# Attention sums as TensorE transposes, a larger share for GpSimd in a new order, and the fifth unit of weights decoded in the second turn

## The edit

The sums are marked as transposes (`is_transpose=True`), with the same accumulation over the key heads. GpSimd takes the low part of the second half of the attention weights, a second difference (unit 7), the two products of unit 2 besides those of units 0, 1, 4 and 5, and the low parts of all four turned rows; ScalarE therefore makes two passes over those weights, and a second copy of the first two turned rows. TensorE gets a step `keep_warm` of ten products with no use ahead of the first projection, and the order of the sums, the turning of x1 and the projections changes. `FIRST_UNITS` falls from 5 to 4: the fifth unit of weights is decoded in turn 1. The second unit's codes are loaded earlier, and it is decoded while the first half of the heads is worked on. The orders of all engines are written anew.

```diff
--- before.py
+++ after.py
@@ -371,11 +372,12 @@
                 load_weights(k)
+            load_unit(1)
             sp.dma_start(bv, bv_d.partition_broadcast(P)).then_inc(biases_loaded, 16)
             sp.dma_start(bo, bo_d.partition_broadcast(P)).then_inc(biases_loaded, 16)
             sp.dma_start(WO[:, :], wo_d).then_inc(wo_loaded, 16)
-            for u in range(1, ALL_UNITS):
+            for u in range(2, ALL_UNITS):
                 load_unit(u)
             for rt in range(TT):
@@ -392,6 +394,11 @@
+            def weights_low(k):
+                pool.wait_ge(wqkv_hi, KT + k + 1)
+                nc.gpsimd.tensor_tensor(wqkv[:, 1, 1, k, :], wraw[:, 1, k, :], wqkv[:, 1, 0, k, :],
+                                        ALU.subtract).then_inc(wqkv_lo_pool, 1)
+
             def rows_bias(rt):
@@ -401,6 +408,8 @@
                 x_low(k)
+            for k in range(KT):
+                weights_low(k)
             def product(n):
@@ -411,7 +420,8 @@
-                pool.wait_ge(pool_angles_ready, 1)
+                pool.wait_ge(pool_angles_ready, POOL_DIFFERENCES.index(u) + 1)
+                ge(pool, dif_used, u - 3)
                 to, of_queries, of_keys = difference_operands(u, pool_queries)
                 nc.gpsimd.tensor_tensor(to, of_queries, of_keys, ALU.subtract).then_inc(dif_ready_pool, 1)
@@ -422,9 +432,9 @@
-                pool.wait_ge(ot_kept, rt - TT // 2 + 1)
+                pool.wait_ge(ot_kept, rt + 1)
                 nc.gpsimd.tensor_tensor(ot[:, rt % 2, 1, :], ot32[:, rt % 2, :], ot[:, rt % 2, 0, :],
-                                        ALU.subtract).then_inc(ot_lo_pool, 1)
+                                        ALU.subtract).then_inc(ot_lo, 1)
             steps = {"wo_low": wo_low, "turned_low": turned_low, "rows_bias": rows_bias, "product": product, "dif": difference}
@@ -437,6 +447,12 @@
+            def second_weights_high(k):
+                act.wait_ge(wraw_loaded[1][k], 16)
+                nc.scalar.activation(wraw[:, 1, k, :], wraw[:, 1, k, :], ACT.Copy, scale=W_SCALE).then_inc(wraw_scaled, 1)
+                act.wait_ge(wraw_scaled, k + 1)
+                nc.scalar.activation(wqkv[:, 1, 0, k, :], wraw[:, 1, k, :], ACT.Copy).then_inc(wqkv_hi, 1)
+
             def square(k):
@@ -477,9 +493,8 @@
                 ge(act, att_ready, rt - 1)
-                nc.scalar.activation(ot[:, rt % 2, 0, :], row_bank[rt], ACT.Copy, scale=O_SCALE).then_inc(ot_hi, 1)
-                if rt >= TT // 2:
-                    nc.scalar.activation(ot32[:, rt % 2, :], row_bank[rt], ACT.Copy, scale=O_SCALE).then_inc(ot_kept, 1)
+                nc.scalar.activation(ot[:, rt % 2, 0, :], row_bank[rt], ACT.Copy, scale=O_SCALE)
+                nc.scalar.activation(ot32[:, rt % 2, :], row_bank[rt], ACT.Copy, scale=O_SCALE).then_inc(ot_kept, 1)
             def keep_high(rt):
@@ -674,7 +689,13 @@
                 else:
-                    own.tick(nc.vector.scalar_tensor_tensor(mine, turns, ROUND, mine, ALU.subtract, ALU.subtract))
+                    in_bank = UNITS - 1 - TT
+                    by_tile = [v.rearrange("p (t n) -> p t n", t=count) for v in (turns, mine)]
+                    own.tick(nc.vector.scalar_tensor_tensor(by_tile[1][:, :in_bank], by_tile[0][:, :in_bank], ROUND,
+                                                            by_tile[1][:, :in_bank], ALU.subtract, ALU.subtract))
+                    dve.wait_ge(dif_ready_pool, 1)
+                    nc.vector.scalar_tensor_tensor(pool_queries, by_tile[0][:, in_bank], ROUND, by_tile[1][:, in_bank],
+                                                   ALU.subtract, ALU.subtract).then_inc(pool_angles_ready, 1)
                 own.wait()
@@ -818,12 +839,6 @@
-            def turned_low(rt):
-
-                dve.wait_ge(ot_hi, rt + 1)
-                nc.vector.scalar_tensor_tensor(ot[:, rt % 2, 1, :], row_bank[rt], O_SCALE, ot[:, rt % 2, 0, :],
-                                               ALU.mult, ALU.subtract).then_inc(ot_lo, 1)
-
             def keep_low(rt):
                 dve.wait_ge(x1_hi, rt + 1)
@@ -939,7 +954,7 @@
                         if a == 1:
-                            pe.wait_ge(wqkv_lo, part * KT + kt + 1)
+                            pe.wait_ge(wqkv_lo_pool if part else wqkv_lo, kt + 1)
                         if b == 1:
                             pe.wait_ge(x_lo, kt + 1)
@@ -1026,19 +1041,22 @@
                             prod[half][:, quarter * KT + h, g, :, :].rearrange("p t d -> p (t d)"), ident,
-                            start=(g == 0), stop=(g == KV_HEADS - 1))
+                            start=(g == 0), stop=(g == KV_HEADS - 1), is_transpose=True)
                 last.then_inc(sum_ready, 1)
+
+            def keep_warm(_):
+                pe.wait_ge(wo_hi, 1)
+                pe.wait_ge(dif_ready, differences_by_vector(UNITS))
+                for _ in range(WARM_UPS):
+                    nc.tensor.matmul(bank[4], wo_halves[:, 0, 0, 0:P], wo_halves[:, 0, 1, :], start=True, stop=True)
             def project_o(rt):
                     pe.wait_ge(wo_lo, 1)
-                if rt < TT // 2:
-                    pe.wait_ge(ot_lo, rt + 1)
-                else:
-                    pe.wait_ge(ot_kept, rt - TT // 2 + 1)
+                pe.wait_ge(ot_kept, rt + 1)
                 for a, h in HALVES:
-                    if a == 1 and rt >= TT // 2:
-                        pe.wait_ge(ot_lo_pool, rt - TT // 2 + 1)
+                    if a == 1:
+                        pe.wait_ge(ot_lo, rt + 1)
                     for kt in range(KT):
                         last = nc.tensor.matmul(row_bank[rt], ot[:, rt % 2, a, kt * P:(kt + 1) * P], wo_halves[:, h, kt, :],
@@ -1098,37 +1116,37 @@
-POOL_TILES = (0, 1)
-POOL_UNITS = tuple(u for u in range(UNITS) if u % TT in POOL_TILES)
-DVE_UNITS = tuple(u for u in range(UNITS) if u % TT not in POOL_TILES)
-
-
-POOL_DIFFERENCES = (3,)
-POOL_ORDER = [("dif", 3), ("product", 0), ("product", 1), ("product", 4), ("product", 5), ("rows_bias", 0), ("rows_bias", 1),
-              ("rows_bias", 2), ("rows_bias", 3), ("wo_low", 0), ("product", 8), ("product", 9), ("product", 12), ("product", 13), ("turned_low", 2), ("turned_low", 3)]
-
-SCALAR_ORDER = ([("prepared", 0), ("narrow", 0), ("square", 0), ("square", 1), ("square", 2), ("square", 3),
+POOL_UNITS = (0, 1, 2, 4, 5)
+DVE_UNITS = tuple(u for u in range(UNITS) if u not in POOL_UNITS)
+
+
+POOL_DIFFERENCES = (3, 7)
+POOL_ORDER = ([("rows_bias", 0), ("rows_bias", 1), ("rows_bias", 2), ("dif", 3), ("product", 0), ("product", 1), ("product", 4), ("product", 5),
+              ("product", 2), ("product", 6), ("rows_bias", 3), ("dif", 7), ("wo_low", 0), ("product", 8), ("turned_low", 0), ("product", 9),
+              ("turned_low", 1), ("product", 12), ("product", 13), ("turned_low", 2), ("turned_low", 3)])
+
+SCALAR_ORDER = ([("prepared", 0), ("narrow", 0), ("square", 0), ("square", 1), ("square", 2), ("square", 3), ("narrow", 1),
                  ("root", 0)] + [("weights_high", k) for k in range(KT)] +
-                [("whi", 0), ("sine", 0), ("sine", 1), ("sine", 2), ("rescore", 0), ("sine", 3), ("rescore", 1),
-                 ("square", 4), ("square", 5), ("narrow", 1), ("root", 1)] + [("wo_split", k) for k in range(KT)] + [("sine", 4),
-                 ("sine", 5), ("rescore", 4), ("turned", 0), ("sine", 6), ("rescore", 5), ("sine", 7),
-                 ("turned", 1), ("narrow", 2), ("table", ACT.Sqrt), ("spread", 0), ("spread", 1), ("deviation", 0),
-                 ("x1", 0), ("x1", 1), ("whi", 1), ("turned", 2), ("keep_high", 0), ("keep_high", 1), ("narrow", 3), ("whi", 2),
-                 ("narrow", 4), ("turned", 3), ("whi", 3), ("whi", 4), ("spread", 2)])
+                [("sine", 0), ("sine", 1), ("sine", 2), ("rescore", 0), ("sine", 3), ("rescore", 1),
+                 ("square", 4), ("square", 5), ("root", 1), ("rescore", 2), ("narrow", 2)] +
+                [("wo_split", k) for k in range(KT)] +
+                [("whi", 0), ("sine", 4), ("sine", 5), ("rescore", 4), ("turned", 0), ("sine", 6), ("rescore", 5), ("sine", 7),
+                 ("turned", 1), ("whi", 1), ("table", ACT.Sqrt), ("spread", 0), ("narrow", 3), ("whi", 2), ("spread", 1),
+                 ("deviation", 0), ("x1", 0), ("x1", 1), ("turned", 2), ("turned", 3), ("keep_high", 0),
+                 ("keep_high", 1), ("whi", 3), ("spread", 2)])
 SCALAR_EARLY = {}
 SCALAR_MIDDLE = {0: [("spread", 3), ("deviation", 1)]}
 VECTOR_ORDER = ([("weights_low_0", k) for k in range(KT)] + [("prepare", 0), ("dq", 0)] +
-                [("rotate", k) for k in range(4)] + [("weights_low_1", k) for k in range(KT)] +
-                [("norm_inverse", 0), ("norm", 0), ("dif", 0), ("dif", 1), ("norm", 1), ("dif", 2), ("value", 0),
-                 ("scores", 0), ("scores", 1), ("value", 1), ("scores", 2), ("product", 2),
-                 ("rotate", 4), ("rotate", 5), ("scores", 3), ("product", 3),
```

(38 more changed lines are left out.)

## The program it belongs to

```python
q, k = rotary(x @ Wq.T + bq), rotary(x @ Wk.T + bk)        # 16 query heads, 8 key heads, 32 wide
v = x @ Wv.T + bv
feats = lambda x: concat([sin(p), cos(p)]) / sqrt(F)       # p = x / |x| @ R.T
qp, kp = feats(q), feats(k)                                # k, v repeated for 16 heads
kv = einsum('bhsf,bhsd->bsfd', kp, v)                      # per token, sum over heads
out = einsum('bhsf,bsfd->bhsd', qp, kv)
x = layernorm(x + out @ Wo.T + bo)
gelu = tanh(0.79788 * (gate + 0.044715 * gate ** 3)) * gate * 0.5 + gate * 0.5
x = layernorm(x + (gelu * up) @ dequant(Wd).T)             # gate = x @ dequant(Wg).T, up alike, 4096 wide
```

## The kernel as it stood

| | before |
|---|---|
| time, median of 3 runs | 350.27 us (349.31 to 375.83) |
| the profiled execution: time, span | 350.2 us, 348.3 us |
| span of the eight cores | 346.1 to 348.3 us |
| busy: TensorE, VectorE, ScalarE, GpSimd | 336.6, 310.6, 192.0, 34.8 us |
| granted TensorE clock, 20 to 340 us | 1.00 of full speed |
| TensorE busy, 49.3 to 89.4 us | 40.1 of 40.1 us |
| VectorE busy, 49.3 to 89.4 us | 38.3 of 40.1 us |

### Profiler output for the unedited kernel

One profiled execution on the slowest core, in us unless ns is written; L12 is line 12 of the kernel. 1 busy time (PEld: TensorE's weight loads), 2 busy tenths in 40 slices (PEclk: granted clock), 3 DMA queues, 4 the chain that ended last, 5 costly groups with the idle time before them and its releaser, 6 DMA issues.

```text
span 348.3 us, 5266 instructions; the slowest of 8 cores (346.1 to 348.3 us)
## 1 busy us (share of the span) xinstructions
PE 336.6 (97%) x1890; PEld 190.2 (55%) x1890; DVE 310.6 (89%) x626; ACT 192.0 (55%) x306; POOL 34.8 (10%) x24
## 2 busy tenths in 40 slices
PE   5999999999999999999999999999999999989992
PEld 1349589698776444444444444444444444557760
DVE  0879999899789999999999999999999999997575
ACT  2556896674764465364455456354555455544355
POOL 0600796701000000000000000000000000000000
PEclk9899999999999999999999999999999999999997
DMA  6985010024113323442233333233234323410003
GB/s 162 317 240 188 1 33 2 0 59 123 32 30 123 120 83 108 112 122 72 111 120 66 117 121 98 85 120 106 77 121 123 113 68 122 120 32 2 0 2 120
DMA packets 17545, 32.86 MB, mean 94 GB/s; under 512 B 1904, under 2 KB 2288, under 8 KB 17392
## 3 DMA queue, kind: packets, MB, share of 16 engines
q1 hardware_dynamic: 16944, 31.48, 29.9%
q10 hardware_dynamic: 576, 1.05, 1.1%
HBM read 31.48 MB, written 1.05 MB: 93 GB/s over the span
## 4 chain that ended last, share of the span: by engine, by line
PE 79%; DVE 10%; issue 5%; DMA 3%; ACT 2%; SPq 0%; ACTq 0%
PE bank L1058 37%; PE bank L1068 18%; PE bank L1026 8%; PE bank L947 4%; PE bank L1007 3%; PE bank L1043 3%; DVE weights L856 3%; DMA zone_a<-xblk 2%; PE bank L979 2%; PE bank L967 2%; DVE zone_c L903 1%; DMA code_ring<-codes 1%; DVE zone_d L873 1%; PE bank L956 1%; DVE zone_c L894 1%
## 5 line engine op out<-in xcount | busy, mean ns | idle before, releaser
L1058 PE MATMUL bank<-x_transposed,zone_a 128*128 128x512 f16 (+1 forms) x384 | 65.0, 326 | 1.0 <-DVE zone_c L907 1.0
L1058 PE MATMUL bank<-x_transposed,weights 128*128 128x512 f16 (+1 forms) x360 | 64.6, 336 | 0.0
L856 DVE SCALAR_TENSOR_TENSOR weights<-fp_bits,scale_ring 128x1024 f32<-128x1024 fp8e5 x48 | 59.3, 1235 | 0.2
L1058 PEld LDWEIGHTS bank<-x_transposed,zone_a 128*128 128x128 f16 x384 | 37.4, 98 | 28.0 <-issue 2.0
L1058 PEld LDWEIGHTS bank<-x_transposed,weights 128*128 128x128 f16 x360 | 35.1, 98 | 28.3 <-issue 1.0
L514 ACT ACTIVATE zone_c<-bank 128x512 f32<-128x512 f32 (+1 forms) x39 | 20.0, 513 | 42.2 <-PE bank L1058 42.2
L1058 PE MATMUL bank<-x_transposed,zone_b 128*128 128x512 f16 x192 | 42.7, 379 | 0.0
L560 ACT ACTIVATE zone_d<-zone_c 128x512 f16<-128x512 f32 (+1 forms) x39 | 21.5, 551 | 36.6 <-DVE zone_c L907 36.6
L494 ACT ACTIVATE codes<-code_ring 128x512 uint8<-128x512 uint8 x48 | 29.8, 621 | 8.4 <-DMA code_ring<-codes 5.3
L1068 PE MATMUL bank<-zone_a,zone_d 128*128 128x512 f16 x144 | 33.5, 379 | 0.0
L1068 PE MATMUL bank<-weights,zone_d 128*128 128x512 f16 x144 | 33.5, 379 | 0.0
(11 more groups left out here) (115 smaller groups left out, 465.1 us busy)
## 6 DMA issues: line engine op xcount, KB each, us to landing
code_ring<-codes SPq DMA_DIRECT2D x48, 256.0 KB, 3.0
scale_ring<-scales SPq DMA_DIRECT2D x48, 256.0 KB, 2.7
zone_a<-wqkv ACTq DMA_DIRECT2D x4, 256.0 KB, 8.9
zone_a<-xblk SPq DMA_DIRECT2D x4, 256.0 KB, 8.5
zone_a<-wqkv SPq DMA_DIRECT2D x4, 256.0 KB, 10.2
rows<-x_rows SPq DMA_DIRECT2D x1, 1024.0 KB, 17.4
wo_rows<-wo SPq DMA_DIRECT2D x1, 1024.0 KB, 20.2
out<-rows SPq DMA_DIRECT2D x4, 256.0 KB, 2.1
```

Source lines behind the costliest of these rows:

```text
L856: nc.vector.scalar_tensor_tensor(by_nibble(two(W32, u, UW)), by_nibble(two(BITS, u, UW).bitcast(F8)), FP4_BITS * FFN_SCALE, two(SCL, u, UC ...
L1058: last = nc.tensor.matmul(ps[:, lo:hi], hidden_weight(c, m, kt, a, nt), xt[:, h, kt, lo:hi], start=(kt == 0 and a + h == 0), stop=(kt == K ...
```

## Expected

The prediction took TensorE to bound the kernel from 49.3 us to the first turn at 89.43 us, with other engines ending that stage after the change. Its sum was 350.3 - 4.3 + 2 = 348.0 us, range 343.5 to 352.5.

## On the chip

The kernel now needs 1.6% more time.

| | before | changed |
|---|---|---|
| time, median | 349.79 us (4 runs) | 355.0 us (4 runs, 354.05 to 357.05) |
| ratio | | 1.016, 95% interval 1.010 to 1.022 |
| the profiled execution: time, span | 350.2 us, 348.3 us | 357.05 us, 355.2 us |
| span of the eight cores in it | 346.1 to 348.3 us | 347.4 to 355.2 us |
| median span of a core, all runs listed | 346.8 us (8 cores) | 349.9 us (32 cores) |

The changed kernel is slower. A typical core takes some 3 us more, and the slowest core, which is the metric, 5 us more.

A forecast was written before the change was run, and what follows sets the result against it.

The forecast's parts named there:

- The sums as transposes: Sums before the first turn: 3.8 us a quarter in place of 7.2 us, so 13.6 us leave TensorE.
- The wait of TensorE for x1: Before x1's transposes: TensorE idles some 4 us until x1 is ready, named within the slower way.
- The fifth unit in the second turn: Turn 1: decoding adds some 3.4 us of VectorE work, put at about 2 us of new TensorE waits.
- that VectorE and ScalarE would reach the scores in time: Ahead of the first turn: VectorE's last product ends about 68.7 us, leading to a first turn near 85 us.
- moved the end of the products 1 us forward: VectorE's last product ends at about 68.7 us, not 69.56, as ScalarE's sines start behind TensorE's norms.
- the forecast 4.3 us: Start of the first turn: near 85 us, some 4.3 us earlier than 89.43 us.
- nothing added for the clock: Whole kernel: the sum of 348.0 us includes no term for a lower granted TensorE clock.
- this way: Wait before x1: clock falls, projections and first turns at half speed, fifth unit's 3.4 us exposed; 354 us, no separate chance.

## Afterwards

### Why the prediction was wrong

Forecast were 348.0 us (343.5 to 352.5), no change to speak of; measured were 355.0 us, a ratio of 1.016.

**The sums as transposes: right.** One record a product and half the time: 7.15 us for two quarters against 14.5 us, 112 ns a product against 225 ns. From the first sum to turn 0 the forecast amounted to 35.8 us, and 35.9 to 37.1 us were measured, against 40.0 to 40.5 us before. The wait of TensorE for x1, put at some 4 us, was 4.35 us. Of 13.6 us taken from TensorE, 3 us were gained in that stage, as VectorE and ScalarE end it.

**The fifth unit in the second turn: right in kind, 0.4 us too small.** It was put at 2 us and cost 2.44 us on every core. With it ahead of the first turn again, the stretch from turn 0 to turn 6 was back at 22.5 to 22.9 us on three cores with an undisturbed clock, and a core took 1.05 us more than the kernel before on its chip, not 3.1 us.

**The step that failed: that VectorE and ScalarE would reach the scores in time.** The forecast let the chain ahead of the sums stand as it was, led by TensorE's norms, and took GpSimd's new work and the early decode of the second unit for free; it moved the end of the products 1 us forward. In fact VectorE's decode and the last steps of its norms stand beside GpSimd's low parts of weights and additions, and both are held up: operations of 0.43 us take 0.9 to 1.5 us, the rescale of 1.24 us takes 2.17 us. From the end of the rotations to the first difference passed 7.35 to 10.42 us, not 5.1 to 5.7 us. ScalarE's sines come late, its squares for the second half stand behind them, and TensorE waits 1.6 to 5.6 us before the second norms. Counted from the first norms, the first sum starts 4.8 us later on a typical core and 10.5 us on the slowest, and that outweighs the 3 us. With GpSimd's low parts of weights and additions left out there, and the early decode kept, those operations took 0.43 and 1.22 us again and TensorE's wait before the second norms was gone: this is shown. Turn 0 then came 66.2 to 67.4 us after the first norms on the four cores that kept most of their clock, 0.5 to 1.7 us sooner than on most cores of the kernel before and not the forecast 4.3 us: from the first sum to turn 0 passed 36.7 to 38.0 us, not 35.8, and that chip's clock was below full ahead of the sums (0.88 in the norms and directions). Moving the decode away from GpSimd did not mend it. With it behind the last product, the wait before the norms fell to 0.9 us, the one for x1 grew from 4.35 to 7.1 us, and a core took 350.65 us, 4.45 us more than the kernel before on its chip.

The Trainium skill, "SBUF — State Buffer", section "SBUF: two separate sides", calls the port pair that VectorE and GpSimd share "an **exclusive lock**, not a bandwidth split", taken by a VectorE operation in a two-port mode or with two SBUF inputs while GpSimd reads SBUF. By that rule an operation waits for the end of one of GpSimd's (1.16 us where nothing holds it up here) and no longer; the trace agrees, as the stretched operations are 0.5 to 1.1 us longer, and the step of the norms that has one input in PSUM kept its 0.69 us beside GpSimd.

**The second step that failed: nothing added for the clock.** The slowest core, and so the time, lost most by it. After its wait of 5.55 us the granted clock stood at 0.50 until the first sums were under way, and norms, directions and the first sums took 20.7 us in place of 13.1 us. One core of the run with the fifth unit back shows its price apart from the lateness: it had the same wait of 3.1 us as a typical core, but kept the lower clock until 60 us, and its turn 0 came 73.15 us after the first norms and not 69.3 to 69.8 us, so some 3.5 us later. The forecast had named this way and its time, 354 us, but placed the fall at the wait for x1. There it is small: the transposes and projections after it take 1.9 us more than before.

The wait is not all of it. With that wait filled by products, a core with no wait in sight fell to 0.50 in the float32 products of 64 columns, and took 356.8 us. With GpSimd's work beside the norms left out, four cores of another chip fell in the same products, again without a wait, after a clock of 0.81. On that chip the slowest cores of the kernel before took 355 to 359.5 us at a mean clock near 0.96, so it may have such falls too; in the eight cores of its one profile there is none. Why a core falls there was not found. The Trainium skill, "TensorE: Matmul & The Clock Gate", section "Part 4: PE-mode transpose", says of transposes that the full clock "doesn't engage" for them. This case's trace does not agree. The clock stayed at 1.00 through 7 us of them (69.0 to 76.2 us on core 5 of the changed kernel) and fell only after the wait behind, and on the slowest core it rose from 0.50 to 0.91 and more (60 to 62 us, and 62 to 64 us) while TensorE had only such sums. Whether sums as transposes make a later fall likelier was not isolated.

**The main cause.** A typical core went from 346.8 to 349.9 us: 4.8 us for a VectorE held up by GpSimd ahead of the sums, and 2.4 us for the fifth unit inside the second turn, less 3.0 us gained with the sums; the inputs arrived some 1 us earlier, and the rest of the kernel took some 0.5 us more. Of the 4.8 us, 2.9 us are TensorE's longer wait before the second norms, and 1.35 us the norms behind it at the lower clock. With both costs taken away cores 4 to 7 took 347.8 us on another chip, 2.05 us less than the kernel before there; with GpSimd's work alone left out 348.95 us, 0.9 us less. The time went up by 5.2 us, more than a typical core did, since in each execution one or more cores take 2.4 to 5.3 us more than that. In the one whose slowest core has a trace, it was the TensorE clock at 1.2 GHz for 16 us behind the longest of the new waits; the slowest cores of the other three executions had a mean clock of 0.971 to 0.977, a typical one 0.986.

### What to carry to other kernels

Work given to GpSimd is not free where VectorE works on SBUF in the same microseconds: look up what stands there, and allow for each of VectorE's operations the rest of one of GpSimd's (0.5 to 1.1 us here; an operation with an input in PSUM and some small ones kept their time). Where TensorE is the bound by a fraction of a microsecond, taking 14 us from it gains 3, so find the engine that is next and what every other part of the change adds to it. And on eight cores a new wait of 3 to 5 us can cost more than itself, since the metric takes the core whose clock fell.

### What the runs showed of the hardware

A 128x128 float32 product marked as a transpose accumulates like another, and takes 112 ns instead of 225 ns, one record and not two. GpSimd and VectorE hold each other up: GpSimd's four low parts took 5.97 us on core 1 of the changed kernel and 4.70 us on core 3, by what VectorE had beside them. TensorE's clock can fall to 0.50 with no wait above 0.2 us, in narrow float32 products (64 columns, between 28 and 40 us: one core that had 1.00 before, and four cores of another run that had 0.81). It can also rise while only transposes run: from 0.50 to 0.91 and more within the sums of the slowest core. And one change can hit the cores of one execution very differently, here 66.6 to 75.0 us from the first norms to turn 0, where the kernel before had 67.9 to 69.6 us.
